# Sums over experts and heads on VectorE: trees of halving adds in place of strided tensor_reduce

### Which function is being tuned?

```python
gate_v = einsum('btc,hec->bthe', x, Ws)
w, sel = top_k(gate_v, K)
mix_v = einsum('bthk,bthke->bthe', sigmoid(w), one_hot(sel, E))
proj_v = einsum('btc,edc->bted', x, Wv)
v = einsum('bthe,bted->bhtd', mix_v, proj_v)        # sum over the 8 experts
probs = softmax(einsum('bhid,bhjd->bhij', q * scale, k))
attn = einsum('bhij,bhjd->bihd', probs, v)
gate_o = einsum('btc,hec->bthe', x, Wd)
mask_o = one_hot(top_k(gate_o, K)[1], E).sum(axis=3)
res = einsum('bthe,bthd,efd->bthf', mask_o, attn, Wo)
return res.sum(axis=2)                               # sum over the 16 heads
```

### Which lines change?

Each `tensor_reduce` over a strided view becomes a tree of `tensor_tensor` adds that halve the data in place. `v_sum` adds 1024, then 512, then 256 elements per partition, the last level going to `v_h`. `o_sum` adds four heads' rows to four (1024 elements), two to two (512), one to one (256); for the second half of the heads a fourth add of 256 takes in `y_half`. A semaphore wait (`step`) stands between levels, and the counts of the shared semaphore `dve_step`, with the waits of TensorE on it, are raised to match.

```diff
--- before.py
+++ after.py
@@ -472,7 +472,8 @@
 
 
         dve_step = Shared(sem("dve_step"), {
-            "out1": 2, "gates": 1, "top": 3, ("top", 3): 4, "v_mul": 1, "v_sum": 1, "o_mul": 1, "o_sum": 1,
+            "out1": 2, "gates": 1, "top": 3, ("top", 3): 4, "v_mul": 1, "v_sum": 3, "o_mul": 1, "o_sum": 3,
+            ("o_sum", 1, 0, 0): 4, ("o_sum", 1, 0, 1): 4, ("o_sum", 1, 1, 0): 4, ("o_sum", 1, 1, 1): 4,
             ("o_mul", 0, 0, 0): 3, ("o_mul", 1, 0, 0): 3, ("out2", 1): 2, "out3": 2, "gqa_proj": 1, "att_norm": 1, ("pj", 1): 2},
             order=DVE_STAGES)
         pool_step = Shared(sem("pool_step"), {"rope": 2, "gqa_proj": 1})
@@ -906,7 +907,7 @@
             @part
             def a_weigh(p, n):
                 if n % 4 == 0:
-                    pe.wait_ge(dve_step.sem, dve_step.at(p, 1, ("v_sum", n // 4, NT - 1)))
+                    pe.wait_ge(dve_step.sem, dve_step.at(p, 3, ("v_sum", n // 4, NT - 1)))
                     pe.wait_ge(v_done.sem, v_done.at(p, 0))
                 pe.wait_ge(t_done.sem, weighed.at(p, 1 + 1))
                 pt = probs_t[n % 2]
@@ -922,7 +923,7 @@
                 for half in range(2):
                     bank = g_bank(p, half + 1)
                     if half == 0:
-                        pe.wait_ge(dve_step.sem, dve_step.at(p, 1, ("o_sum", 1, NT - 1, 1)))
+                        pe.wait_ge(dve_step.sem, dve_step.at(p, 4, ("o_sum", 1, NT - 1, 1)))
                     for m in range(2):
                         for t in range(NT):
                             last = transpose(bank[:, m * T + t * P:m * T + (t + 1) * P],
@@ -1579,9 +1580,14 @@
             @part
             def v_sum(p, quarter, t):
                 last_piece(p)
-                last = dve.tensor_reduce(v_h[:, t, 256 * quarter:256 * quarter + 256].rearrange("p (h d) -> p h d", h=H // 4),
-                                         prod[:, t, :].rearrange("p (h e d) -> p h d e", h=H // 4, e=E), AX.X, ALU.add)
-                mark(p, last)
+                half = E * DH // 2
+                piece = prod[:, t, :].rearrange("p (h m) -> p h m", h=H // 4)
+                step(p, dve.tensor_tensor(piece[:, :, 0:half], piece[:, :, 0:half], piece[:, :, half:2 * half], ALU.add))
+                half //= 2
+                step(p, dve.tensor_tensor(piece[:, :, 0:half], piece[:, :, 0:half], piece[:, :, half:2 * half], ALU.add))
+                half //= 2
+                mark(p, dve.tensor_tensor(v_h[:, t, 256 * quarter:256 * quarter + 256].rearrange("p (h d) -> p h d", h=H // 4),
+                                          piece[:, :, 0:half], piece[:, :, half:2 * half], ALU.add))
 
             def maxima(p, n):
                 dve.wait_ge(s_full.sem, s_max.at(p, 1))
@@ -1617,9 +1623,15 @@
             def o_sum(p, half, t, k):
                 cols = slice(256 * k, 256 * k + 256)
                 dst = (y_e[:, t, :], y_half[t])[1 - half][:, cols]
-                first, count = (1, H // 2) if half == 0 else (t, 1 + H // 2)
+                piece = sums_prod[:, 1:1 + H // 2, cols]
                 last_piece(p)
-                mark(p, dve.tensor_reduce(dst, sums_prod[:, first:first + count, cols].rearrange("p s m -> p m s"), AX.X, ALU.add))
+                for n in (4, 2):
+                    step(p, dve.tensor_tensor(piece[:, 0:n, :], piece[:, 0:n, :], piece[:, n:2 * n, :], ALU.add))
+                if half == 0:
+                    mark(p, dve.tensor_tensor(dst, piece[:, 0, :], piece[:, 1, :], ALU.add))
+                else:
+                    step(p, dve.tensor_tensor(piece[:, 0, :], piece[:, 0, :], piece[:, 1, :], ALU.add))
+                    mark(p, dve.tensor_tensor(dst, piece[:, 0, :], y_half[t][:, cols], ALU.add))
 
             @part
             def out2(p, t):
```

### What did one profiled run look like?

The page is one execution under the profiler, slowest core; times in us unless marked ns, Lnnn a source line. Parts: engine busy times, 40 slices in busy tenths (PEclk is TensorE's granted clock), DMA queues, the critical chain, the costliest instruction groups (busy, mean ns, idle before and its releaser), DMA issues.

```text
span 2972.1 us, 40485 instructions
## 1 busy us (share of the span) xinstructions
PE 2639.7 (89%) x13861; PEld 2057.1 (69%) x13954; DVE 2481.2 (83%) x2699; ACT 1199.4 (40%) x3645; POOL 485.6 (16%) x486
## 2 busy tenths in 40 slices
PE   5668688999999998989999999989899999999988
PEld 4565566767767676767677676767677776777766
DVE  7956998898889898888988898988988888989821
ACT  3222233443435353534434353534444343535332
POOL 0000003030303021030303030210303030302020
PEclk7677696988979797979889797979798897979676
DMA  6550000000000000000000000000000000000000
GB/s 176 134 136 4 4 1 4 1 5 4 5 4 5 5 1 8 1 9 1 5 4 5 4 2 8 1 9 1 9 1 5 4 5 4 1 4 1 4 4 4
DMA packets 49737, 44.09 MB, mean 15 GB/s; under 512 B 27492, under 2 KB 44772, under 8 KB 49444
## 3 DMA queue, kind: packets, MB, share of 16 engines
q1 hardware_dynamic: 48228, 36.81, 4.8%
q10 hardware_dynamic: 1280, 4.20, 0.6%
HBM read 24.22 MB, written 18.09 MB: 14 GB/s over the span
## 4 chain that ended last, share of the span: by engine, by line
issue 36%; PE 34%; POOL 14%; DVE 11%; DMA 2%; ACT 1%; SPq 1%; DVEq 0%; POOLq 0%; ACTq 0%
PE bank L812 18%; POOL rg L1800 4%; PE bank L683 4%; PE bank L898 3%; DVE arena L1622 3%; POOL qk_pad L1822 2%; DVE negmax L1589 2%; PE bank L1017 2%; DVE arena L1612 2%; PE bank L760 2%; PE bank L1015 2%; DVE arena L1582 1%; POOL qk_pad L1824 1%; POOL rstd L1769 1%; POOL rqk L1760 1%
## 5 line engine op out<-in xcount | busy, mean ns | idle before, releaser
L1220 ACT ACTIVATE arena<-bank,negmax 128x256 f32<-128x256 f32 (+1 forms) x1024 | 448.8, 447 | 423.6 <-DVE negmax L1589 420.1
L683 PE MATMUL bank<-ident,arena 128*128 128x128 f32 x2470 | 441.9, 314 | 151.3 <-ACT arena L1226 45.6
L812 PE MATMUL bank<-arena 128*128 128x64 f32 (+2 forms) x3200 | 527.4, 303 | 46.8 <-DVE arena L1516 46.8
L683 PEld LDWEIGHTS bank<-ident,arena 128*128 128x128 f32 x2470 | 333.8, 161 | 320.8 <-issue 149.7
L812 PEld LDWEIGHTS bank<-arena 128*128 128x128 f32 x3200 | 487.2, 223 | 65.6 <-DVE arena L1516 47.0
L1622 DVE TENSOR_REDUCE arena<-arena 128x256 f32<-128x2048 f32 (+1 forms) x128 | 495.0, 3867 | 1.7
L1582 DVE TENSOR_REDUCE arena<-arena 128x256 f32<-128x2048 f32 x128 | 473.3, 3698 | 1.7
L1589 DVE TENSOR_REDUCE negmax<-bank 128x2 f32<-128x512 f32 x512 | 348.8, 684 | 56.9 <-PE bank L1017 50.9
L1226 ACT ACTIVATE arena<-bank 128x512 f32<-128x512 f32 (+1 forms) x512 | 281.1, 549 | 229.4 <-PE bank L683 229.2
L1769 POOL TENSOR_TENSOR rstd<-ve,minus_half 128x2 f32<-128x2 f32 x96 | 67.3, 705 | 1514.3 <-DVE ve L1482 1294.6
L1612 DVE TENSOR_TENSOR arena<-arena 128x2048 f32<-128x2048 f32 x128 | 293.9, 2296 | 4.5
(11 more groups left out here) (207 smaller groups left out, 3701.9 us busy)
## 6 DMA issues: line engine op xcount, KB each, us to landing
x0s<-arena ACTq DMA_DIRECT2D x16, 256.0 KB, 4.5
fc_fold<-arena SPq DMA_DIRECT2D x4, 1024.0 KB, 9.5
pj_fold<-arena SPq DMA_DIRECT2D x4, 1024.0 KB, 10.0
arena<-x0s SPq DMA_DIRECT2D x32, 128.0 KB, 2.4
out<-arena SPq DMA_DIRECT2D x16, 256.0 KB, 4.1
arena<-L_ffn_fc_mix SPq DMA_DIRECT2D x2, 1024.0 KB, 5.7
arena<-L_ffn_pj_mix SPq DMA_DIRECT2D x2, 1024.0 KB, 5.0
arena<-L_ffn_Wq SPq DMA_DIRECT2D x1, 1024.0 KB, 7.1
```

The costliest lines, as they stand in the source:

```text
L683: return pe.transpose(o, i, ident[0:k, 0:k])
L812: last = pe.matmul(o, lhs(i), rhs(i), start=(i == 0), stop=(i == n - 1))
L1220: last = act.activation(probs[place(p, n)][:, t, 0:widths[t]], S_BANKS[place(p, n)][:, t * T:t * T + widths[t]], ACT.Exp, bias=negmax[:, p ...
```

### What were the times without the change?

| | |
|---|---|
| time, median of 3 | 2958.97 us (2949.12 to 2959.23) |
| span of the profiled execution | 2972.1 us |
| granted TensorE clock, mean | 0.828 of full speed |
| TensorE busy | 2639.7 us (89%) |
| VectorE busy | 2481.2 us (83%), 2699 instructions |
| ScalarE busy | 1199.4 us (40%) |
| GpSimd busy | 485.6 us (16%) |
| `v_sum` reduces (L1582) | 128, 473.3 us |
| `o_sum` reduces (L1622) | 128, 495.0 us |
| one round, between the same GpSimd root in two rounds | 1503.62 to 1667.49 us |

### What happened to the run time?

New time over old: 0.9586, so faster.

The changed kernel takes 2844.14 us (median of 4 runs, 2826.02 to 2849.50) against 2959.10 us before: 0.9586 of the time, 95% interval 0.9542 to 0.963. The prediction said 2800, within 2700 to 2890. The gain it forecast, 159 us, was 44 us too large.

A forecast was written before the change was run, and what follows sets the result against it. The prediction took VectorE and TensorE to share the limit in turns: VectorE in the head sums, TensorE in the expert sums. 11 us over 16 rounds is 176 us; 2959 - 176 + 20 gives about 2800 us, range 2700 to 2890.

The forecast's parts named there:

- The price of a tree: Each VectorE sum: a tree takes about 2.4 us against 3698 ns for a reduce of 2048, saving 320 us of VectorE.
- The expert sums are mostly hidden: Where TensorE is full at full clock, only the last expert sums before GpSimd's rotation count, about 3 us a round.
- 80% of the head sums, 8 us a round: Where VectorE is full and TensorE at half clock, about 80% of the eight head sums' saving reaches the end, 8 us.
- GpSimd's slowed rotation costs 20 us: VectorE's new adds slow GpSimd's small adds in the rotation's chain, costing 1 to 2 us a round, about 20 us.
- The clock was put only in the lower bound: In the head-sum stretch, shorter starvation may lift TensorE's granted clock; no size given, counted only in the lower bound.

### Why was the prediction right in direction and range, and too large in its sum?

**What the time did.** With the strided reduces as trees of adds the kernel takes 2844 us instead of 2959, 4.1% less; 2800 had been predicted, within 2700 to 2890. VectorE lost 317 us of work (2481.2 to 2164.0 us busy). Only 115 us of it reached the end.

One round of the pipeline took 163.8 us before and 156.9 us after in the mean. It is told here in the order of TensorE's work: the seam (from the transposes of the rotated heads, over the loop's jump, to the product with `rqk`), the middle (to the first `wk_t` product), the dense stretch (to the first `w_fc` product), the tail (to the first `w_pj` product) and the last ten (us, to the next transposes).

**The price of a tree: right.** The step took 1.04 ns an element from VectorE's multiplies and made a tree 2.4 us against 3.70 for a strided reduce of 2048, 320 us in all. Measured were 1219 + 716 + 449 ns and 0.08 us of semaphore waits, and 317 us in all.

**The expert sums are mostly hidden: right as to place, too small as to worth.** TensorE runs back to back at 2.4 GHz through the dense stretch, 57.85 of 58.00 us, and this stretch lasted 58.0 us in every kernel whose sums ran faster, even with two thirds of the levels left out. The step counted 3 us a round for the expert sums behind it. With trees in the expert sums alone the kernel took 0.974 of the time, and the round was 5.4 us shorter. 1.9 us came from the tail, where VectorE had been 99% busy. 1.6 us were idle time of TensorE in the seam and the middle, mostly in the middle, which the lead of VectorE out of the tail took away. The rest, about 1.9 us, goes for the most part with a higher granted clock in the seam in some of the rounds.

**80% of the head sums, 8 us a round: the step that failed.** It took VectorE's full load next to TensorE's half clock (8.00 of 8.00 us busy, clock 0.50) to mean that nearly all that VectorE saves is won, and it added this term to that of the expert sums. With trees in the head sums alone the round was 4.7 us shorter and the time 0.973. In the changed kernel the seam and the middle, which hold most head sums, gave 5.1 us a round together (77.4 to 72.3), a part of it owed to the expert trees: 3.1 us of TensorE's idle time, and 2.0 us because 4 us less of its work ran at 1.2 GHz. The terms don't add: each half of the change alone is worth 2.6 to 2.7%, both together 4.1%. TensorE's idle time in these stretches fell by 1.6 us with the expert trees, by 2.8 with the head trees and by 3.1 with both, and what the clock gave was 1.6, 2.8 and 2.0 us.

**GpSimd's slowed rotation costs 20 us: wrong.** It does slow down, from 11.0 to 14.1 us. With the one sum beside it put back as a reduce it was 11.0 us again, and the kernel took the same time, 0.9594 of before against 0.9586. In the changed kernel TensorE comes to the rotated heads 0.6 us after the rotation ends, in every round of the loop, so only this small margin hid the slowing. The Trainium skill (GPSIMD Engine Reference, section 1, Specifications) states that GpSimd's SBUF interfaces are shared with VectorE and contend with instructions of two SBUF inputs; by that rule, adds slow GpSimd and reduces of one input don't, and the trace agrees with 0.52 and 0.53 us beside the reduce, 0.96 and 1.44 beside the adds.

**The clock was put only in the lower bound.** It decides how much of the saved time is seen. In the seam and the middle the changed kernel still runs at a mean granted clock of 0.79 and 0.68 in one round, against 0.73 and 0.70 before: about half of 72 us a round at 1.2 GHz. What TensorE did before a fall is in its timeline: it stood idle for 2.9 to 3.6 us at the jump of the loop, and for 1.4 us each ahead of two products that wait for VectorE. In a kernel with two of three tree levels left out, rounds with the same work on every engine and 6.1 and 6.4 us of idle time on TensorE took 145.7 us at 0.88 and 0.84 of the clock in these two stretches, and 158.1 us at 0.74 and 0.69. The Trainium skill (TensorE: Matmul & The Clock Gate, Part 1) says that the gate's window runs freely and isn't started by the kernel. The changed kernel's rounds of 153.4 to 161.5 us with one program would agree with this, but the runs don't show what picks a round.

**The main cause of the outcome.** The change gives 4.1%, 6.9 us of a round of 163.8, for two reasons. First, VectorE held TensorE up in the middle and the tail, and the trees shorten these waits: TensorE's idle time falls from 5.00 to 1.93 us and from 1.54 to nothing, 4.6 us. Second, its clock was higher: its busy time at 1.2 GHz in seam and middle falls from 38.3 to 34.3 us, worth 2.0 us. The seam's whole gain, 3.15 us, is of this second kind, for its idle time stayed (5.75 and 5.74 us). That fewer waits for VectorE brought the clock is argued from the timelines and not tested alone. It gives no more, though VectorE saved 20 us a round, because TensorE alone sets the pace in 84.6 of the remaining 156.9 us (leaving out another 30 us of VectorE work a round changed these by nothing), and because in the other 72 us it still stands idle for 7.7 us and loses another 17 us by running 34.3 us of its work at 1.2 GHz. That the clock is a real loss, and not a mere companion of the waits, is shown by the rounds of 145.7 and 158.1 us above, with the same work and nearly the same waits. The changed kernel with 19 unread matmuls a round added took 2745 us, with 16.1 us at 1.2 GHz instead of 34.3; but 5.7 of its 8.2 us a round come from the seam, where the idle stretch at the loop's jump vanished in most rounds, and that wasn't separated from the added matmuls.

### What carries over to other kernels?

A strided f32 tensor_reduce over 8 inputs, 3.70 us here, is worth replacing by in-place halving adds, 2.46 us, waits included. Before summing what it will bring, cut the round at instructions of the other engine and look for stretches in which that engine never waits: nothing is won there. Two savings that feed the same wait are priced together and not one by one, and where the granted clock is below 1, look for the idle stretch just before it (here the jump of the loop, and short waits for VectorE): the same work took 12.4 us more in a round at the lower clock, and the whole change gave 6.9.

### What did the runs show of the hardware?

- The jump of the loop costs TensorE an idle stretch of 2.9 to 4.8 us in most rounds of most of these kernels, and the clock falls to 1.2 GHz in it, for 6.8 to 20.5 us. Nine packets of instructions on queue 8 go with each such round, and none with a round that lacks the stretch: 147 packets where every round has it, 129 where two lack it, 120 where three do, 49 where it is gone in 7 of 8 rounds of the table, with a seam of 29.4 to 32.6 us in these instead of 37.
- The longer VectorE program has such a stretch too. VectorE's waits in the changed kernel, in the profile from 1000 to 2800 us (us in total, times, longest):

```profile
DVE arena L1629 <- issue: 22.5, 9, 2.8
```

  It stands ahead of the first head sum behind the jump. Queue 14 has 144 packets of instructions where before, and with either half of the change alone, it had 82 or 83, and these kernels show no such wait. It cost nothing that can be seen: VectorE waits for TensorE for up to 5.8 us right after it.
- GpSimd's small multiplies beside VectorE's adds take 0.96 and 1.44 us instead of 0.52, and up to 2.57 us beside its multiply of 2048 elements. The adds stretch too: of 512 elements, 0.89 us beside the rotation and 0.69 elsewhere, and since only one add in eight stands beside it, the mean of 716 ns hides this:

```profile
1528.12 0.89 DVE L1587 TENSOR_TENSOR arena<-arena 128x512 f32<-128x512 f32 x1
```
